# A stationary operand 128 columns wide instead of 80 in the matmuls of a mixture of experts

**Trace summary.** The page is one execution under the profiler, slowest core; times in us unless marked ns, Lnnn a source line. Parts: engine busy times, 40 slices in busy tenths (PEclk is TensorE's granted clock), DMA queues, the critical chain, the costliest instruction groups (busy, mean ns, idle before and its releaser), DMA issues.

```text
span 1293.2 us, 16564 instructions
## 1 busy us (share of the span) xinstructions
PE 1246.4 (96%) x6064; PEld 871.1 (67%) x6064; DVE 891.3 (69%) x865; ACT 753.7 (58%) x848; POOL 0.2 (0%) x4
## 2 busy tenths in 40 slices
PE   5988999979999999999999999999999999999998
PEld 3436577767667866686677668667766776677665
DVE  4213244464987498859866985888598759876984
ACT  1100333344776477657757783877577667756772
POOL 0000000000000000000000000000000000000000
PEclk9997999979999899999999999999999999999999
DMA  7506000243999499869987996899599969977990
GB/s 267 212 1 260 1 1 1 66 143 121 354 356 348 176 344 372 286 243 355 358 291 258 358 361 231 300 348 371 189 348 362 329 213 349 373 277 259 352 332 33
DMA packets 140667, 329.70 MB, mean 255 GB/s; under 512 B 15458, under 2 KB 34229, under 8 KB 139870
## 3 DMA queue, kind: packets, MB, share of 16 engines
q1 hardware_dynamic: 140638, 329.30, 71.0%
HBM read 328.24 MB, written 1.05 MB: 255 GB/s over the span
## 4 chain that ended last, share of the span: by engine, by line
PE 95%; DVE 2%; ACT 1%; DMA 1%; issue 1%; SPq 0%; ACTq 0%; DVEq 0%
PE ps L1128 18%; PE ps L1121 18%; PE ps L1132 9%; PE ps L1123 9%; PE ps L1138 7%; PE ps L1153 7%; PE ps L1060 3%; PE ps L1080 2%; PE ps L954 2%; PE ps L925 2%; PE ps L1161 1%; PE ps L1032 1%; PE ps L1092 1%; PE ps L1176 1%; PE ps L1000 1%; PE ps L1017 1%
## 5 line engine op out<-in xcount | busy, mean ns | idle before, releaser
L761 DVE TENSOR_TENSOR w_lo<-raw,w_hi 128x2048 fp32r<-128x2048 f32 x288 | 654.6, 2289 | 181.7 <-ACT w_hi L492 181.4
L492 ACT ACTIVATE w_hi<-raw 128x2048 fp32r<-128x2048 f32 x288 | 551.2, 1918 | 142.2 <-PE ps L1153 56.7
L1121 PE MATMUL ps<-w_hi,xs_hi 128*80 128x512 f32 x512 | 202.1, 395 | 1.7 <-DVE w_lo L761 1.2
L1121 PE MATMUL ps<-w_hi,xs_lo 128*80 128x512 f32 x512 | 200.7, 392 | 0.0
L1128 PE MATMUL ps<-w_hi,hid_hi 128*80 128x512 f32 x512 | 162.6, 399 | 0.0
L1128 PE MATMUL ps<-w_hi,hid_lo 128*80 128x512 f32 x512 | 159.7, 393 | 0.0
L1132 PE MATMUL ps<-w_lo,hid_hi 128*80 128x512 f32 x512 | 139.0, 393 | 0.0
L1123 PE MATMUL ps<-w_lo,xs_hi 128*80 128x512 f32 x512 | 138.4, 391 | 0.0
L1121 PEld LDWEIGHTS ps<-w_hi,xs_hi 128*80 128x80 f32 x512 | 75.6, 148 | 46.1 <-DVE w_lo L761 2.0
L1132 PEld LDWEIGHTS ps<-w_lo,hid_hi 128*80 128x80 f32 x512 | 75.7, 148 | 42.6
L1128 PEld LDWEIGHTS ps<-w_hi,hid_lo 128*80 128x80 f32 x512 | 75.7, 148 | 42.4
(11 more groups left out here) (223 smaller groups left out, 1255.3 us busy)
## 6 DMA issues: line engine op xcount, KB each, us to landing
raw<-in_L_ffn_w_dram SPq DMA_DIRECT2D x256, 1024.0 KB, 5.4
raw<-in_L_ffn_sw_dram SPq DMA_DIRECT2D x32, 1024.0 KB, 6.9
ring<-in_L_attn_Wout_dram SPq DMA_DIRECT2D x4, 2048.0 KB, 15.1
ring<-in_ctx_dram SPq DMA_DIRECT2D x2, 2048.0 KB, 9.2
ring<-in_L_attn_Wkvb_dram SPq DMA_DIRECT2D x1, 4096.0 KB, 25.0
ring<-in_L_attn_Wqb_dram SPq DMA_DIRECT2D x1, 3072.0 KB, 17.1
arena<-in_L_attn_Wkva_dram SPq DMA_DIRECT2D x1, 1280.0 KB, 16.1
x_sb<-in_x_dram SPq DMA_DIRECT2D x1, 1024.0 KB, 5.5
```

Source lines behind the costliest of these rows:

```text
L492: nc.scalar.activation(w_s[0][:, n % SPLIT, :], raw[:, n % RAW, :], ACT.Copy).then_inc(w_hi_done, 1)
L761: nc.vector.tensor_tensor(w_s[1][:, n % SPLIT, :], raw[:, n % RAW, :], w_s[0][:, n % SPLIT, :].bitcast(F32), ALU.subtract).then_inc(w_lo_d ...
L1121: mm(to, xs_s[part][:, 4 * x + c, :], hi[:, c, :], start=(x == 0 and c == 0 and part == 0), stop=False)
```

**Starting point.**

- time, median of 3 (lowest to highest): 1292.0 us (1291.7 to 1292.52)
- span of the profiled execution: 1293.2 us
- TensorE matmuls, busy: 1246.4 us (96%), 6064 matmuls
- TensorE weight loads, busy: 871.1 us (67%)
- VectorE busy: 891.3 us (69%)
- ScalarE busy: 753.7 us (58%)
- one weight load, 80 columns (L1121, L1128): 148 ns
- one weight load, 128 columns (L1153): 188 ns
- HBM read and written: 328.24 MB, 1.05 MB
- share of the chain that ended last: PE 95%, DVE 2%, ACT 1%, DMA 1%

**Task.**

```python
for k in range(K):                      # K = 2 choices, cap = 40 places each
    ...
    buf = jnp.zeros((E, cap, D), x.dtype).at[e, pos_c].set(xt * keep[:, None].astype(x.dtype), mode='drop')
    h = gelu(jnp.einsum('ecd,edf->ecf', buf, w1) + b1[:, None, :])
    y = jnp.einsum('ecf,efd->ecd', h, w2) + b2[:, None, :]
    a = jnp.einsum('ecr,erd->ecd', gelu(jnp.einsum('ecd,edr->ecr', buf, wd)), wu)
    y = y + a
    ...
sh = gelu(xt @ sw1 + sb1) @ sw2 + sb2
sh = sh + gelu(xt @ swd) @ swu
```

**Change tried.** The operands xs and hid get 48 more columns behind their last 80, set to zero once, and the stationary operand of the experts' w1 and w2 matmuls, and of the adapter's product at the end of an expert, is read 128 columns wide from the place where the 80 began. Columns 80 to 127 are thus the next operand's first 48 columns, or the zeros; for the adapter they are the neighbouring memory. PSUM rows 80 to 127 are written and nobody reads them.

```diff
--- before.py
+++ after.py
@@ -51,6 +51,7 @@
 TOPK = 2
 CAP = int(TOK * 1.25 / E)
 SLOTS = TOPK * CAP
+PAD = P - SLOTS
 F = 4096
 NF = F // P
 AR = 32
@@ -220,8 +221,10 @@
         w_s = [sb(f"w_{n}", [P, SPLIT, HT], F32R) for n in ("hi", "lo")]
         raw = sb("raw", [P, RAW, HT])
         sel = sb("sel", [P, NT, E * SLOTS])
-        xs_s = [sb(f"xs_{n}", [P, NC, SLOTS], F32R) for n in ("hi", "lo")]
-        hid_s = [sb(f"hid_{n}", [P, 2, 4, SLOTS], F32R) for n in ("hi", "lo")]
+        xs_w = [sb(f"xs_{n}", [P, NC * SLOTS + PAD], F32R) for n in ("hi", "lo")]
+        xs_s = [w[:, 0:NC * SLOTS].rearrange("p (c s) -> p c s", c=NC) for w in xs_w]
+        hid_w = [sb(f"hid_{n}", [P, 2, 4 * SLOTS + PAD], F32R) for n in ("hi", "lo")]
+        hid_s = [w[:, :, 0:4 * SLOTS].rearrange("p b (j s) -> p b j s", j=4) for w in hid_w]
         shid_s = [sb(f"shid_{n}", [P, 4, TOK], F32R) for n in ("hi", "lo")]
         y_s = [sb(f"y_{n}", [SLOTS, 2, HALF], F32R) for n in ("hi", "lo")]
         ct_e = sb("ct_e", [SLOTS, TOK], F32R)
@@ -237,6 +240,7 @@
         wd_sb = late_part(5376, [NC, AR])
         wub_sb = late_part(5632, [2, HALF], rows=AR + 1)
         ga = late_part(6656, [SLOTS], rows=AR + 1)
+        ga_w = late_part(6656, [P], rows=AR + 1)
         gs = late_part(6736, [TOK], rows=AR + 1)
         swub_sb = late_part(8464, [2, HALF], rows=AR + 1)
         ps = stack.enter_context(nc.psum_tensor("ps", [P, 8, HALF], F32))
@@ -798,6 +802,10 @@
             nc.vector.memset(ga[AR:AR + 1, :], 1.0)
             nc.vector.memset(gs[AR:AR + 1, :], 1.0)
             nc.vector.memset(ct_e[:, :].bitcast(F32), 0.0)
+            for w in xs_w:
+                nc.vector.memset(w[:, NC * SLOTS:NC * SLOTS + PAD].bitcast(F32), 0.0)
+            for w in hid_w:
+                nc.vector.memset(w[:, :, 4 * SLOTS:4 * SLOTS + PAD].bitcast(F32), 0.0)
             for y in y_s:
                 nc.vector.memset(y[:, :, :].bitcast(F32), 0.0)
             nc.vector.memset(tok_w_e[:, :], 0.0)
@@ -1101,6 +1109,10 @@
                     last = mm(ps[0:AR, 7, 0:SLOTS], wd_sb[:, c, :], xs[:, c, :], start=(c == 0), stop=(c == NC - 1))
                 last.then_inc(adapt_ps, 1)
 
+            def wide(slots, j):
+
+                return slots[:, j * SLOTS:j * SLOTS + P]
+
             def half(e, n):
 
                 (kind, k), x = ROUND[n // 2], n % 2
@@ -1115,21 +1127,21 @@
                     pe.wait_ge(y_ready, e + 1)
                 pe.wait_ge(w_lo_done, NHALF * e + n + 1)
                 if kind == "w1":
-                    to = ps[0:SLOTS, k % 2, :]
+                    to = ps[:, k % 2, :]
                     for c in range(4):
                         for part in range(2):
-                            mm(to, xs_s[part][:, 4 * x + c, :], hi[:, c, :], start=(x == 0 and c == 0 and part == 0), stop=False)
+                            mm(to, wide(xs_w[part], 4 * x + c), hi[:, c, :], start=(x == 0 and c == 0 and part == 0), stop=False)
                     for c in range(4):
-                        last = mm(to, xs_s[0][:, 4 * x + c, :], lo[:, c, :], start=False, stop=(x == 1 and c == 3))
+                        last = mm(to, wide(xs_w[0], 4 * x + c), lo[:, c, :], start=False, stop=(x == 1 and c == 3))
                 elif kind == "w2":
                     for j in range(2):
                         for part in range(2):
                             for a in range(2):
-                                mm(ps[0:SLOTS, 3 + a, :], hid_s[part][:, k % 2, 2 * x + j, :], hi[:, j, a * HALF:(a + 1) * HALF],
+                                mm(ps[:, 3 + a, :], wide(hid_w[part][:, k % 2, :], 2 * x + j), hi[:, j, a * HALF:(a + 1) * HALF],
                                    start=(k == 0 and x == 0 and j == 0 and part == 0), stop=False)
                     for j in range(2):
                         for a in range(2):
-                            last = mm(ps[0:SLOTS, 3 + a, :], hid_s[0][:, k % 2, 2 * x + j, :], lo[:, j, a * HALF:(a + 1) * HALF],
+                            last = mm(ps[:, 3 + a, :], wide(hid_w[0][:, k % 2, :], 2 * x + j), lo[:, j, a * HALF:(a + 1) * HALF],
                                       start=False, stop=False)
                 elif kind == "s1":
                     for j in range(2):
@@ -1173,7 +1185,7 @@
                 if n == FIRST_HALF["w2", STEPS - 1] + 1:
                     pe.wait_ge(wub_in, 32 * e + 32)
                     for a in range(2):
-                        last = mm(ps[0:SLOTS, 3 + a, :], ga, wub_sb[:, a, :], start=False, stop=True)
+                        last = mm(ps[:, 3 + a, :], ga_w, wub_sb[:, a, :], start=False, stop=True)
                     last.then_inc(y_ps, 1)
 
 
```

**After the run.** Run time went up by 0.70%.

| | before | after |
|---|---|---|
| time, median (lowest to highest) | 1294.29 us (1291.58 to 1299.48) | 1303.68 us (1301.99 to 1305.15) |
| span of the profiled execution | 1293.2 us | 1301.2 us |
| TensorE matmuls, busy | 1246.4 us | 1254.7 us |
| TensorE weight loads, busy | 871.1 us | 993.1 us |
| weight load of the experts (x 512 per group) | 148 ns | 188 ns |

The changed kernel is slower by less than one per cent: its time is 1.0070 of the time before (95% interval 1.0053 to 1.0087), that is 6.9 to 11.3 us more. (The time before, 1292.0 us in three executions, is 1294.29 us in twelve.)

A forecast was written before the change was run, and what follows sets the result against it. TensorE was taken to bound the kernel; 10.1 us and 0.4 us off, against half of at most 2.6 us of exposed loads, made about 9 us less, 1282.7 us. It expected 1282.5 us, between 1279 and 1291.

The forecast's parts named there:

- TensorE sets the time: Between 320 and 1280 us: TensorE busy 959.73 of 960 us, waiting 1.2 us, so matmul spacing goes straight into the end.
- the price of the width: w1 and w2 of the experts: 128 wide instead of 80 takes 3.3 ns off each of 3072 matmuls, 10.1 us off.
- The exposed loads: First load behind each of 64 groups of short transposes: 40 ns more exposed, at most 2.6 us, half counted.
- The adapter's product: Plain f32 products at an expert's end: 468 ns at 80 wide, 454 at 128; 32 x 14 ns, 0.4 us off.
- way to the other side: Shared expert's PSUM banks or operand starts explain the 3.3 ns; no gain, exposed loads give 1294 us; chance of slower 0.09.

**Why the prediction was wrong.**

1. That TensorE sets the time and that its waits stay small was right: after the change it was busy for 959.56 of 960 us and waited 1.0 us for another engine. Every ns of distance went into the time.

2. The step that failed is the price of the width. The prediction compared w1's matmuls, 80 wide, with those of the shared expert's s2, 128 wide, took the difference of 3.3 ns as the effect of the width alone, and multiplied by 3072: 10.1 us off. (The row that it names, 2.75 us for 12 matmuls, gives 229.2 ns and not 230, so 2.5 ns; over the whole kernel w1 and w2 stood at 230.5 ns and s2 at 226.7.) The two differed in their addresses as well. With the padding left in and every matmul 80 wide again where it had been, s2, whose code is the same, went to 232.6 ns; with its stationary operand shid moved on to its old remainder modulo 256, among wide operands, it came back to 227.3 ns. So 226.7 ns belonged to 128 columns at one certain address, and could not be carried over to w1 and w2, whose blocks lie elsewhere.

3. In place of that gain, the widened matmuls in blocks of 320 bytes stand at 232.1 ns, 1.6 ns more than before: 4.9 us. In the kernel with the padding but 80 columns they stand at 231.1 ns, so some 1.8 us of it are the shifted addresses and 3.1 us the width in this layout. In another layout the same width gains: with each block of 80 places on 512 bytes of its own, so that every stationary block starts at the same remainder modulo 256 as the streamed weights, w1 and w2 stood at 228.1 ns when read 128 wide, and the kernel at 0.9976 of the time before; read 80 wide they stood at 233.0 ns, and the kernel at 1.0073. With the stationary operands of the 128-wide one moved by 128 bytes they went to 233.1 ns and the kernel to 1.0101; with the streamed weights moved by as much, back to 228.2 ns and 0.9969.

4. What the prediction left out is that padding moves neighbours. shid and all behind it start 1152 bytes later, and s2, which the change doesn't name, lost 2.3 us. The prediction had looked for changes only in the instructions of the diff. (The combination lost 0.9 us too. Half of that is the clock, which fell earlier in its last eight matmuls; the cause of the rest is open, as most of it stayed when its operands were moved back to their old remainder: 227.6 ns before, 234.5 after the change, 231.9 then.)

5. The exposed loads were seen and undersized by half: behind each of the 64 groups of short transposes the first distance grew from 272.7 to 315.4 ns, 2.7 us in all. The prediction named 2.6 us as a bound and counted half. Their size could be read from the two loads, 188 instead of 148 ns. The Trainium skill, page "TensorE: Matmul & The Clock Gate", section "LDWEIGHTS (loading the stationary operand)", has the load grow with the columns at 1.2 GHz, which by that page makes an estimate of 40 ns for 48 columns; the trace agrees on the growth, with 188 - 148 = 40 ns. The whole loads are longer than the estimates of 67 and 107 ns by the same rule, and the measurement decides. The Trainium skill's section "Weight-path perf modes — Fast Weight Load (FWL) and DoubleRow" lets a load of 128 columns be a fast one only where the type isn't FP32; no faster load is seen here, the 128 columns took longer.

6. The adapter's product went the wrong way too: two f32 products at 454 and 468 ns per record had been read as wide against narrow, and widening the second took it from 1.87 to 1.91 us for four, 0.3 us in all. With the padding alone it stayed at 1.87 us.

The main cause of the measured outcome (1.0070 of the time before, 9 us) is thus the distance between matmuls on an engine that has no slack: 4.9 us in w1 and w2, through moved addresses and a width that costs at these addresses, 2.7 us in loads that short transposes can't cover, and 2.3 us in s2 through its moved address. With 0.9 us in the combination and 0.3 us in the adapter's product that is 11.1 us on the traces. The ratio of the medians gives 6.9 to 11.3 us; the two profiled executions give 8.0 us, because in the one of before the clock fell to its lower level for 6.8 us and cost it 3.2 us.

The prediction's own way to the other side held a part of this: that the 3.3 ns might belong to where the shared expert's operands start, or to its four PSUM banks in turn. It priced that at no gain, 1294 us, and not at a loss in s2 itself. The banks weigh little: with the addresses alike, in blocks of 512 bytes and 128 wide, w1 (one bank) stood at 227.9 ns, w2 (two) at 228.2 and s2 (four) at 226.8.

The rival, that the width alone sets the distance, falls with the kernel that has the padding and 80 columns: it was still 1.0036 of before (1.0023 to 1.0048), and s2 stayed slow. That the shift alone is everything falls as well: the changed kernel lies above that one, at 1.0070 (1.0053 to 1.0087).

The Trainium skill, page "TensorE: Matmul & The Clock Gate", section "Step-by-step: what each phase is for", says that the load of the next stationary operand has a read port of its own and takes no SBUF bandwidth from the running matmul. Whatever the ports do, the two operands are not independent for these fp32r matmuls: moving the stationary operand by 128 bytes against the streamed one took the distance from 228.1 to 233.1 ns. The Trainium skill's section "Back-to-back issue gap", on the same page, gives 216 ns for an isolated matmul of 512 columns at full clock and some 131 ns for one in a sustained stream of loads and matmuls. The measurement decides otherwise for fp32r: neither w1 nor w2 nor s2 had a mean below 226.7 ns in any kernel of this case.

Left open: why the distance of the addresses matters, whether 256 bytes is the right modulus, why 80 columns do badly at the very distance where 128 do best (233.0 against 228.1 ns), and why s1 with 256 streamed columns doesn't react. Not tried: 80 columns with every block 128 bytes from the weights modulo 256, where w2's matmuls stood at 229 ns in the kernel before and loads stay short.

**What to carry to other kernels.**

When TensorE is full, compare two matmul streams for their distance only after their operands' addresses are compared too, and before adding padding ask which tensors behind it move. With fp32r operands, 128 columns and 512 bytes from block to block, with stationary and streamed operand at the same remainder modulo 256, gave the shortest distance here (228 ns in w1 and w2, 227 ns in s2, 0.9976 of before); with 80 columns the same placement gave 233 ns and 1.0073. A wider stationary operand also makes every load longer (148 to 188 ns), and that shows wherever the matmul ahead of it is short.

**What the runs showed of the hardware.**

- The distance between fp32r matmuls of 512 columns depends on the relative address of its two operands: 226.7 to 228.2 ns with 128 columns where all operands are at a distance of 0 modulo 256, 232.6 to 233.4 ns at a distance of 128; shifting both operands alike by 128 bytes changed nothing (228.1 and 228.2 ns).
- It interacts with the width: at a distance of 0, 80 columns gave 233.0 ns and 128 columns 228.1 ns; at a distance of 128, 80 columns gave 229 ns (w2, inside mixed layouts) and 128 columns 233.1 ns; in mixed layouts 80 columns gave 230.5 and 231.1 ns and 128 columns 232.1 ns.
- Behind short transposes (0.28 us for four) the first matmul's distance to the next was 273 ns with 80-column loads and 313 to 316 ns with 128-column loads in every kernel.
- The granted clock fell to its lower level in the middle of a stretch in which TensorE was busy without a gap, in the profiled execution before and not in the one after, at a cost of 3.2 us. With 80 columns in blocks of 512 bytes it did so three times in one execution of 1312.7 us.
